# A third double PSUM bank for attention scores, 1024-column projection pieces, and weight casts issued in the first gate/up pass

### What does this kernel compute?

```python
def reference(x, ...):                       # x: (4, 4096, 2048) float32
    xn = layernorm(x)
    # attention, 16 heads, low-rank q (1536) and kv (512), 128 nope + 64 rope dims
    q_c  = rms_norm(xn @ wq_down.T) ; kv_c = rms_norm(xn @ wkv_down.T)
    q    = concat(q_c @ wq_up.T, rope(q_c @ wq_rope.T))
    k, v = split(kv_c @ wkv_up.T) ; k = concat(k, rope(xn @ wk_rope.T))
    s    = softmax(causal(q @ k.T / sqrt(192))) @ v @ wo.T
    # feed-forward, hidden 2048, inner 5632
    g    = silu(xn @ gate_w.T * gate_s) * (xn @ up_w.T * up_s)
    g    = silu((g @ down_w.T) * down_s)
    return x + s * g
```

### What does the change do?

Attention gets three PSUM tiles of 1024 columns in place of two, and the two separate projection tiles go. Score units and projection pieces take the three tiles in turn (`ring`), and each waits for the emptying of the tile three uses before. A projection piece is two of the former pieces: 1024 columns, emptied by one ScalarE instruction, ten pieces per head. The lag grows from five units to six, the probability buffers from four to five, the buffers of transposed probabilities from six to seven. The casts of the down weights (44 pieces of 512 KB) and of the output weights (8 pieces of 1 MB) leave attention; each is issued behind the gate/up load of a block of the first pass. The loads of the last phase that read the cast weights wait for the last cast.

```diff
@@ -178,8 +178,8 @@
     return ap2d.rearrange("p (a f) -> p a f", a=nchunks)
 
 
-LAG = 5
-NP, NPT = 4, 6
+LAG = 6
+NP, NPT, NS = 5, 7, 3
 BORDER = [15, 0, 14, 1, 13, 2, 12, 3, 11, 4, 10, 5, 9, 6, 8, 7]
 
 
@@ -714,9 +714,8 @@
             bia = [sb(f"bia{i}", [128, 1], F32) for i in range(8)]
             fac = [sb(f"fac{i}", [128, 1], F32) for i in range(8)]
             linv = [sb(f"linv{i}", [128, 1], F32) for i in range(2)]
-            ps_s = [ps(f"ps_s{i}", [128, 1024], F32) for i in range(2)]
+            ps_s = [ps(f"ps_s{i}", [128, 1024], F32) for i in range(NS)]
             ps_o = [ps(f"ps_o{i}", [128, 512], F32) for i in range(2)]
-            ps_u = [ps(f"ps_u{i}", [128, 512], F32) for i in range(2)]
 
             UNITS = []
             for h in range(NH):
@@ -727,8 +726,8 @@
             NU = len(UNITS)
             PER_H = NU // NH
             PIECES = []
-            for c in range(4):
-                PIECES += [("q", c), ("k", c), ("k", c + 4), ("v", c), ("v", c + 4)]
+            for c in range(2):
+                PIECES += [("q", 2 * c), ("k", 2 * c), ("k", 2 * c + 4), ("v", 2 * c), ("v", 2 * c + 4)]
             NPC = len(PIECES)
             AT = {}
             for k in range(NPC):
@@ -753,6 +752,18 @@
                 return ev
 
             EV = steps()
+            ring, freed = {}, []
+            for ev_ in EV:
+                if ev_[0] in ("S", "piece"):
+                    ring[ev_] = len(freed)
+                    freed.append(f"b_exp_{ev_[1]}" if ev_[0] == "S" else f"b_ue_{ev_[1]}_{ev_[2]}")
+
+            def buf(ev_):
+                return ps_s[ring[ev_] % NS]
+
+            def emptied(ev_):
+                k = ring[ev_] - NS
+                return freed[k] if k >= 0 else None
 
             def b_sync(e):
                 ot_next = 0
@@ -793,7 +804,6 @@
                     dst = oscr.rearrange("(g p) (h f) -> p g h f", p=128, h=NH)
                     kb.inc(e.dma_start(out=dst[:, :, h, :], in_=r3(ot[h % 2][:], 4)), f"ost{h % 2}", 16)
                     kb.mark(f"b_ost_{h}", f"ost{h % 2}")
-                W = NIC * 512 // 4
                 for h in range(NH):
                     if h + 2 < NH:
                         kb.wait(e, "p", f"b_pc_{h}_{NPC - 1}")
@@ -801,13 +811,6 @@
                     if 1 <= h and h + 1 < NH:
                         kb.wait(e, "p", f"b_s_{LASTU[h - 1]}")
                         load_qp(h + 1)
-                    db, z = h // 4, h % 4
-                    kb.inc(e.dma_start(out=d16[db * 128:(db + 1) * 128, z * W:(z + 1) * W],
-                                       in_=down_d[db * 128:(db + 1) * 128, z * W:(z + 1) * W]), "dcast", 16)
-                    if z == 0:
-                        kb.inc(e.dma_start(out=wo16[db * 128:(db + 1) * 128, :],
-                                           in_=wo_d[db * 128:(db + 1) * 128, :]), "dcast", 16)
-                    kb.mark("b_cast", "dcast")
                     if h >= 1:
                         store_o(h - 1)
                 store_o(NH - 1)
@@ -815,46 +818,45 @@
             def b_tensor(e):
                 for c in range(8):
                     kb.wait(e, f"kv{c}", f"r_kv_{c}")
-                np_ = 0
                 for ev_ in EV:
                     if ev_[0] == "piece":
                         _, h, k = ev_
-                        kind, c = PIECES[k]
+                        kind, c0 = PIECES[k]
                         kb.wait(e, f"wu{h % 2}", f"b_wu_{h}")
-                        kb.wait(e, "a", f"b_ue_{np_ - 2}")
-                        bk = ps_u[np_ % 2]
+                        kb.wait(e, "a", emptied(ev_))
                         W = wup[h % 2]
-                        if kind == "q":
-                            for r in range(NRQ):
-                                mm_ = e.matmul(bk[:], W[:, (8 + r) * 128:(9 + r) * 128],
-                                               qraw[:, r * OWN + c * 512:r * OWN + (c + 1) * 512],
-                                               start=(r == 0), stop=(r == NRQ - 1))
-                        elif kind == "k":
-                            for r in range(NRKV):
-                                mm_ = e.matmul(bk[:], W[:, r * 128:(r + 1) * 128],
-                                               kvcn[:, r * S + c * 512:r * S + (c + 1) * 512],
-                                               start=(r == 0), stop=(r == NRKV - 1))
-                        else:
-                            for u in range(4):
+                        for z in range(2):
+                            c = c0 + z
+                            bk = buf(ev_)[:, z * 512:(z + 1) * 512]
+                            if kind == "q":
+                                for r in range(NRQ):
+                                    mm_ = e.matmul(bk, W[:, (8 + r) * 128:(9 + r) * 128],
+                                                   qraw[:, r * OWN + c * 512:r * OWN + (c + 1) * 512],
+                                                   start=(r == 0), stop=(r == NRQ - 1))
+                            elif kind == "k":
                                 for r in range(NRKV):
-                                    k0 = r * S + (c * 4 + u) * 128
-                                    mm_ = e.matmul(bk[:, u * 128:(u + 1) * 128], kvcn[:, k0:k0 + 128],
-                                                   W[:, (4 + r) * 128:(5 + r) * 128],
+                                    mm_ = e.matmul(bk, W[:, r * 128:(r + 1) * 128],
+                                                   kvcn[:, r * S + c * 512:r * S + (c + 1) * 512],
                                                    start=(r == 0), stop=(r == NRKV - 1))
+                            else:
+                                for u in range(4):
+                                    for r in range(NRKV):
+                                        k0 = r * S + (c * 4 + u) * 128
+                                        mm_ = e.matmul(bk[:, u * 128:(u + 1) * 128], kvcn[:, k0:k0 + 128],
+                                                       W[:, (4 + r) * 128:(5 + r) * 128],
+                                                       start=(r == 0), stop=(r == NRKV - 1))
                         kb.inc(mm_, "p")
-                        kb.mark(f"b_u_{np_}", "p")
                         kb.mark(f"b_pc_{h}_{k}", "p")
-                        np_ += 1
                     elif ev_[0] == "S":
                         n = ev_[1]
                         h, i, s_, ns, _ = UNITS[n]
                         w = width(i, s_, ns)
                         if n % PER_H == 0:
-                            kb.wait(e, "a", f"b_ue_{(h + 1) * NPC - 1}")
+                            kb.wait(e, "a", f"b_ue_{h}_{NPC - 1}")
                             kb.wait(e, f"qp{h % 2}", f"b_qp_{h}")
                             kb.wait(e, "g", "b_init")
-                        kb.wait(e, "a", f"b_exp_{n - 2}")
-                        P = r3(ps_s[n % 2][:], 2)
+                        kb.wait(e, "a", emptied(ev_))
+                        P = r3(buf(ev_)[:], 2)
                         diag = s_ == ns - 1
                         qs = slice(i * 128, (i + 1) * 128)
                         ks = [slice(z * OWN + s_ * 512, z * OWN + s_ * 512 + w) for z in range(2)]
@@ -892,7 +894,7 @@
                         h, i, s_, ns, _ = UNITS[n]
                         w = width(i, s_, ns)
                         kb.wait(e, "a", f"b_exp_{n - 7}")
-                        kb.go(e, lambda: e.tensor_reduce(nmx[n % 8][:], r3(ps_s[n % 2][:], 2)[:, :, 0:w],
+                        kb.go(e, lambda: e.tensor_reduce(nmx[n % 8][:], r3(buf(ev_)[:], 2)[:, :, 0:w],
                                                          AX.XY, ALU.max, negate=True),
                               [("p", f"b_s_{n}")], "v")
                         if s_ == 0:
@@ -937,7 +938,7 @@
                         if n >= NP:
                             kb.wait(e, f"t{(n - NP) % NPT}", f"b_t_{n - NP}")
                         kb.go(e, lambda: e.activation(r3(pp[n % NP][:, 0:2 * w], 2),
-                                                      r3(ps_s[n % 2][:], 2)[:, :, 0:w], AF.Exp,
+                                                      r3(buf(ev_)[:], 2)[:, :, 0:w], AF.Exp,
                                                       bias=bia[n % 8][:], scale=scq[:, i:i + 1]),
                               [("v", f"b_bia_{n}")], "a", f"b_exp_{n}")
                         if s_ > 0:
@@ -948,17 +949,16 @@
                     elif ev_[0] == "piece":
                         _, h, k = ev_
                         kind, c = PIECES[k]
-                        bk = ps_u[np_ % 2]
                         if k == 0 and h >= 2:
                             kb.wait(e, "p", f"b_pv_{LASTU[h - 2]}")
                         if kind == "q":
-                            dst, src = qn[h % 2][:, c * 512:(c + 1) * 512], bk[:]
+                            dst, src = qn[h % 2][:, c * 512:(c + 2) * 512], buf(ev_)[:]
                         elif kind == "k":
```

(23 more changed lines are left out.)

### Where does the old version spend its time?

How to read it: one execution, slowest core, us unless ns; L and a number is a source line. 1 busy time by engine, 2 the same in 40 slices (tenths; PEclk the granted TensorE clock), 3 DMA queues, 4 the chain that set the end, 5 groups by cost and what they waited for, 6 DMA issues and landing times.

```text
span 4693.3 us, 57615 instructions; the slowest of 8 cores (4635.0 to 4693.3 us)
## 1 busy us (share of the span) xinstructions
PE 3775.5 (80%) x22128; PEld 1896.8 (40%) x22128; DVE 1598.3 (34%) x3298; ACT 1205.3 (26%) x1751; POOL 365.6 (8%) x455
## 2 busy tenths in 40 slices
PE   1777796766676667756775999999799999999998
PEld 0333343444344444434442444444344444444443
DVE  2444335665565556655673111110000111110100
ACT  1222104544454445545552000000000111000000
POOL 0111230000000000000000000000000100000101
PEclk9887798998898888988998999999899999999999
DMA  8555246787878787788777344445655443434564
GB/s 180 137 139 139 61 110 104 116 116 115 101 121 116 116 109 119 111 106 113 121 118 180 72 78 75 78 74 176 190 189 194 84 81 72 81 72 135 175 197 157
DMA packets 778331, 566.60 MB, mean 121 GB/s; under 512 B 689232, under 2 KB 697680, under 8 KB 766928
## 3 DMA queue, kind: packets, MB, share of 16 engines
q1 hardware_dynamic: 711840, 318.04, 35.3%
q0 software_dynamic: 37424, 171.46, 20.2%
q10 hardware_dynamic: 28800, 73.41, 5.1%
HBM read 499.34 MB, written 73.40 MB: 122 GB/s over the span
## 4 chain that ended last, share of the span: by engine, by line
PE 65%; DMA 16%; DVE 12%; issue 3%; ACT 2%; another core or an unknown queue 1%; SPq 0%; POOL 0%; ACTq 0%; DVEq 0%; POOLq 0%
PE bk L1065 25%; PE bk L1085 11%; DMA pt<-pp 8%; DVE nmx L895 6%; PE bk L1104 5%; PE ps_mm L427 4%; PE ps_u L829 4%; PE ps_o L883 3%; PE ps_s L862 3%; DMA dw<-d 3%; PE ps_s L865 3%; PE ps_kv L427 2%; PE ps_u L834 2%; PE ps_r L665 2%; DMA xt<-xn 2%
## 5 line engine op out<-in xcount | busy, mean ns | idle before, releaser
L939 ACT ACTIVATE pp<-ps_s,bia,scq 128x1024 bf16<-128x1024 f32 (+3 forms) x640 | 690.1, 1078 | 861.0 <-DMA pt<-pp 345.6
L895 DVE TENSOR_REDUCE nmx<-ps_s 128x1 f32<-128x1024 f32 (+3 forms) x640 | 680.3, 1063 | 665.8 <-PE ps_s L869 436.5
L883 PE MATMUL ps_o<-vv,pt 128*128 128x129 bf16 x4352 | 370.1, 226 | 471.8 <-DMA pt<-pp 327.6
L1065 PE MATMUL bk<-xc,gw 128*128 128x512 bf16 x2816 | 643.0, 382 | 48.5 <-DMA uw<-upP 48.5
L1085 PE MATMUL bk<-dw,hdn 128*128 128x512 bf16 x2816 | 616.7, 381 | 56.1 <-DMA dw<-d 53.9
L1065 PE MATMUL bk<-xc,uw 128*128 128x512 bf16 x2816 | 636.5, 379 | 0.0
L883 PEld LDWEIGHTS ps_o<-vv,pt 128*128 128x128 bf16 x4352 | 287.0, 100 | 631.9 <-issue 607.4
L1121 DVE SCALAR_TENSOR_TENSOR hdn<-bk,us_s,sg 128x512 bf16<-128x512 f32 x176 | 132.1, 751 | 1137.7 <-PE bk L1065 1061.5
L1085 PEld LDWEIGHTS bk<-dw,hdn 128*128 128x128 bf16 x2816 | 275.8, 98 | 395.1 <-issue 69.2
L1065 PEld LDWEIGHTS bk<-xc,gw 128*128 128x128 bf16 x2816 | 276.9, 98 | 386.1 <-issue 58.2
L862 PE MATMUL ps_s<-kk,qn 128*128 128x512 bf16 (+3 forms) x1280 | 349.2, 355 | 97.0 <-ACT fac L944 86.8
(11 more groups left out here) (101 smaller groups left out, 2696.2 us busy)
## 6 DMA issues: line engine op xcount, KB each, us to landing
dw<-d SPq DMA_DIRECT2D x176, 512.0 KB, 4.6
gw<-gateP POOLq DMA_DIRECT2D x88, 512.0 KB, 5.1
uw<-upP POOLq DMA_DIRECT2D x88, 512.0 KB, 7.1
xb<-xk ACTq DMA_DIRECT2D x32, 1024.0 KB, 6.4
wo_s<-wo SPq DMA_DIRECT2D x16, 2048.0 KB, 9.6
d<-downP POOLq DMA_DIRECT2D x16, 1408.0 KB, 22.1
xo<-xk ACTq DMA_DIRECT2D x64, 256.0 KB, 4.9
out<-xo ACTq DMA_DIRECT2D x64, 256.0 KB, 6.1
```

The lines of the kernel that those rows point to most:

```text
L883: mm_ = e.matmul(ps_o[n % 2][:, 0:129], pt[n % NPT][:, j * 128:(j + 1) * 128], V[:, kt, 0:129], start=(j == 0), stop=(j == 2 * nt - 1))
L895: kb.go(e, lambda: e.tensor_reduce(nmx[n % 8][:], r3(ps_s[n % 2][:], 2)[:, :, 0:w], AX.XY, ALU.max, negate=True), [("p", f"b_s_{n}")], "v")
L939: kb.go(e, lambda: e.activation(r3(pp[n % NP][:, 0:2 * w], 2), r3(ps_s[n % 2][:], 2)[:, :, 0:w], AF.Exp, bias=bia[n % 8][:], scale=scq[:, ...
L1065: mm_ = e.matmul(bk[pr * 2 + z][:], W[u_i % 2][:, dc * 128:(dc + 1) * 128], xc[hf][:, dc * 512:(dc + 1) * 512], start=(dc == 0), stop=(dc ...
```

### What were the times without the change?

| what | value |
|---|---|
| time, median of 3 runs | 4666.86 us (4663.15 to 4667.15) |
| the profiled execution's own time | 4694.81 us |
| its span, slowest of 8 cores | 4693.3 us (4635.0 to 4693.3) |
| TensorE matmul busy | 3775.5 us, 80% |
| VectorE, ScalarE busy | 1598.3 us, 1205.3 us |
| attention, first to last score maximum | about 700 to 2510 us |
| exponential of a unit, x640 | 690.1 us busy, 1078 ns each |
| maximum of a unit, x640 | 680.3 us busy, 1063 ns each |
| DMA down cast, 1408 KB, x16 | 22.1 us from issue to landing |
| DMA output-weight cast, 2048 KB, x4 | 45.7 us in one case in attention |
| DMA up-projection load, 640 KB, x16 | 8.1 us median, 6.6 to 27.2 |
| DMA gate and up loads, 512 KB, x88 each | 5.1 and 7.1 us |
| wait pieces on the transpose in the chain, 1050 to 1620 us | 26.9, 49.2, 19.1, 32.7, 14.6, 47.6 us |

### What did the forecast say?

The prediction took attention to be bound by TensorE's waits, for transposed probabilities and for VectorE and ScalarE. From 4667 us it took 320 (stalls) and 100 (short waits), added 30 (gate/up pass): about 4277, predicted as 4275, range 4180 to 4390.

### Faster or slower?

Faster: a run takes 5.3% less time than it did.

| what | before | after |
|---|---|---|
| time, median of 4 runs | 4667.0 us (4663.15 to 4672.0) | 4426.16 us (4411.02 to 4851.69) |
| ratio, with its 95% interval | | 0.9473 (0.944 to 0.9505) |
| span of the profiled execution, slowest core | 4693.3 us | 4417.1 us |
| attention on core 4, first to last start of an exponential | 703.4 to 2471.5 us | 698.0 to 2229.3 us |
| matmul work of the first gate/up pass on core 4, about | 2505 to 3116 us | 2269 to 2891 us |

A forecast was written before the change was run, and what follows sets the result against it.

The forecast's parts named there:

- The stalls come back: Attention: with the casts out, nearly all of TensorE's 300 us wait for transposed probabilities returns, priced at 320 us over 16 heads.
- The rival that the up-projection load made the stalls: Attention: stalls belong to that load, so only 200 us return; part of the 4717 us case; slower by over 0.2%: 0.03.
- 112 and 96 us for a head: Attention: a head of 672 matmuls takes about 112 us now, 96 at the rate of the better stretch.
- one with a 15 us stall: Attention: the better stretch, in which TensorE began 839 matmuls in 120 us, against 572 with a 49 us stall.
- The bill in the gate/up pass: First gate/up pass: moved casts bring the DMA share near 0.8; eight blocks with a 1 MB piece do not quite fit; 30 us.
- the forecast's slow case: Casts stay as slow as in attention, stretching the gate/up pass some 250 us, and only 200 us return: 4717 us; slower: 0.03.
- The third score buffer lets the scores run ahead: Attention: scores run ahead of the maximum and the exponential, returning half of the short waits, about 100 us.
- the short waits: Attention: TensorE's short waits for VectorE and ScalarE, about 220 us in 1,700 us.
- The larger projection pieces cost little: Attention: the larger projection pieces were claimed to cost little; no time was charged for them.
- the sum of 4277: Whole kernel: 4667 - 320 - 100 + 30, about 4277 us.

### Why was the prediction right in its direction and wrong in its size?

The main cause of the gain is that the weight casts left attention, and the main cause of the shortfall is that the rest of the change did not help attention as it stands, and in one part cost it time. With the casts moved alone the kernel took 4376 and 4389 us, about 300 less than the 4680 to 4685 of the kernel before beside it, while the whole change measured a ratio of 0.9473, which is about 245 us. The forecast was 4275 us, with a range up to 4390; the result was 4426 in the median.

**The stalls come back: nearly right.** The forecast was that the stalls of 19 to 49 us per head belong to the casts and that 320 us of 4667 return. With the casts moved alone attention on core 4 went from 1768 to 1481 us, 287 less (307 less in the mean of the eight cores), and TensorE's wait for the transposed probabilities from 297 us to 13. The rival that the up-projection load made the stalls is out: that load stayed where it was. The 320 was worked out loosely: it is 20 us a stall for 16 heads, while the forecast's own figures of 112 and 96 us for a head would give 256; and in the stretch that gave the 96, which it called one with a 15 us stall, TensorE itself waited 6.7 us. The Trainium skill, page "DMA: Bandwidth & Descriptors", section "Queues, rings and completion order", states that a transfer's semaphore lands only after every earlier write of the same DMA engine, across its queues. The trace fits that a transpose can be held by another queue's transfers: one that left 1 us ahead of a 1408 KB and a 2048 KB cast, and 1 us behind an up-projection load, was in flight for 44 us, where the median is 3.1; with the casts moved alone the longest was 10.7. It landed within 0.5 us of the larger cast, 38 us after the load, which had taken 6.2 us; but the casts were issued after it, so the order of issue alone does not put it behind them. Whether it was held by that rule or by a lack of bandwidth no run here separates.

**The bill in the gate/up pass: right in kind, over-sized.** The casts, moved into the first gate/up pass, were forecast to bring the DMA share there near 0.8 and to cost 30 us. The share was 0.82, and the pass grew from 611 to 622 us. The loads landed later (the up weights after 9.7 us), but inside a block of 14 us. The 250 us in the forecast's slow case do not follow from its rows: 16 casts of 22.2 us and four of 45.7 beside loads that take 44% of 620 us would be some 190 us too many.

**"The third score buffer lets the scores run ahead and returns half of the short waits, about 100 us": this step failed.** With projection pieces of the old width, the three tiles, the longer lag and the deeper buffers took attention from the 1481 us that the casts alone left to 1474: 7 us. The step counted buffers and did not follow the order of the queues. In each step VectorE took the maximum of the new scores first (1.06 us mean) and then merged the output of seven units back; TensorE's product with the values waits for the merge of two units before, and the next scores stand behind that product. So a third tile cannot be filled early. Turning the two operations round, and nothing else, took the changed kernel from a ratio of 0.9473 to one of 0.9079 (4250 us): waits for merges fell from 242 to 18 us in 1,280 us, and attention from 1531 to 1359. That is near the 1,348 us that the forecast would amount to on this core (1768 less 320 and 100), but it took an order that the change did not have. Only in that order is the ring worth more than those 7 us: two score tiles with the same order and lag gave 1417 us, the ring with equal pieces 1369. So of the 112 us below 1481 the order, with the lag and its buffers, made 64 on the old tiles, and the ring 48 on top. The Trainium skill, page "PSUM — Partial Sum Buffer", section "Engine vs sequencer instructions", states that VectorE's queue is strictly first in, first out and that matmuls start and complete in program order; the trace agrees for VectorE: a merge of 0.28 us started only at 1484.46 us, behind a maximum that had started at 1483.01 and the bias behind that, 1.45 us later.

**"The larger projection pieces cost little": this step failed too.** With pieces of 512 columns in place of 1024, and all else as changed, attention took 1474 us instead of 1531, and the kernel 4374 to 4384 us, a ratio of 0.9344 instead of 0.9473. A query piece of 1024 columns keeps TensorE from new scores for 5 us, and a VectorE that has at most a unit in hand runs dry: one such gap was 4.96 us. The forecast weighed the work of the pieces, which is the same, and not how long the other engines get no work. With the merge ahead the wide pieces cost nothing (1359 us against 1369).

In sum, on core 4's attention: 287 us gained by the casts, about 7 by the ring with its lag and buffers, 57 lost by the wide pieces, which is the measured 237. In the mean of cores 4 to 7 it is 310, 5 and 44, which makes 270. Against the forecast's terms core 4 misses 33 us on the casts, 93 on the ring and 57 on the pieces and has 19 to spare on the gate/up pass: 164 us, where the kernel's time missed the sum of 4277 by 149.

What stays open: the lag and the probability buffers were not tried apart from the ring. More output tiles within the two output banks, another way to loosen the merge, were not tried.

### What carries over to other kernels?

A further buffer helps only if the engine that fills it can reach the filling instruction; follow the order of both engines' queues round the loop, and see whether a release stands behind new work, before pricing a buffer. When an in-order engine frees something for another and also takes new work, try letting it free first: here that alone was worth 172 us of attention. Large transfers that share DMA engines with short ones on the critical path are better placed in a phase where loads have time to spare: here they cost 11 us there, at 0.82 of the DMA engines' time, and about 290 in attention.

### What was not expected of the hardware?

The DMA engines carried a share of 0.82 in the gate/up pass with a loss of 11 us in 611, and TensorE's granted clock stayed at 0.99 there.

The clock that a stall costs was less than the 120 us stretches suggest (0.82 on average with a 49 us stall, 1.00 without). This is TensorE's timeline of the kernel before, on core 4, after a stall of 36 us:

```profile
2090.22 1.03 PE L883 MATMUL ps_o<-vv,pt 128*128 128x129 bf16 x8 [35.99 <-DMA pt<-pp]
...
2092.18 1.07 PE L883 MATMUL ps_o<-vv,pt 128*128 128x129 bf16 x8
...
2094.07 0.62 PE L883 MATMUL ps_o<-vv,pt 128*128 128x129 bf16 x8
```

Eight matmuls took 1.03 and 1.07 us right behind the stall and 0.62 us 4 us later; the granted clock was 0.57 in 2050 to 2090 us, mostly the stall, 0.64 in 2089 to 2095 us, and 1.00, the level of 2.4 GHz, in 2095 to 2105. So the low clock in such a stretch is for the most part that of idle time, and by an estimate from these rows the slow matmuls behind a stall cost about a microsecond or two.
